# Second choices' code table made earlier and held as weights; first four row blocks transposed one at a time, with four unread products behind them

**Trace summary.** One profiled execution on the slowest core, in us unless ns is written; L12 is line 12 of the kernel. 1 busy time (PEld: TensorE's weight loads), 2 busy tenths in 40 slices (PEclk: granted clock), 3 DMA queues, 4 the chain that ended last, 5 costly groups with the idle time before them and its releaser, 6 DMA issues.

```text
span 1185.9 us, 16918 instructions
## 1 busy us (share of the span) xinstructions
PE 1115.9 (94%) x5771; PEld 968.2 (82%) x5771; DVE 806.5 (68%) x1474; ACT 430.6 (36%) x818; POOL 571.7 (48%) x427
## 2 busy tenths in 40 slices
PE   8999999999999999999995469999999999999996
PEld 5877888888888888887884358989898989999896
DVE  5578999589999999999567865444444444444443
ACT  5321222333233333332555512534444444444332
POOL 3201000377777777774340232666575657575722
PEclk9999999999999999999885558999999999999999
DMA  7110022442011110102432232653535444433322
GB/s 272 36 36 12 14 51 45 143 122 90 25 31 33 33 33 33 33 22 72 142 125 96 74 90 44 192 128 80 135 88 129 97 118 103 111 54 80 65 33 27
DMA packets 73841, 93.37 MB, mean 79 GB/s; under 512 B 5780, under 2 KB 61844, under 8 KB 73800
## 3 DMA queue, kind: packets, MB, share of 16 engines
q1 hardware_dynamic: 55784, 60.97, 16.6%
q0 software_dynamic: 18016, 31.86, 13.8%
HBM read 65.31 MB, written 23.31 MB: 75 GB/s over the span
## 4 chain that ended last, share of the span: by engine, by line
PE 76%; issue 12%; DVE 5%; ACT 3%; POOL 2%; DMA 1%; SPq 0%; DVEq 0%; POOLq 0%; ACTq 0%
PE ps L1518 28%; PE ps L1673 19%; PE ps L1689 12%; PE ps L1690 6%; PE ps L1429 3%; PE ps L1546 2%; PE ps L1652 2%; DVE arena_rounded L864 1%; ACT ps L810 1%; POOL hT_low L577 1%; PE ps L1569 1%; ACT qkv L759 1%; DMA arena<-in_w_qkv 1%; PE ps L1394 1%; PE ps L1450 1%
## 5 line engine op out<-in xcount | busy, mean ns | idle before, releaser
L1673 PE MATMUL ps<-arena_rounded,w_high 128*128 128x384 f32 (+1 forms) x768 | 212.3, 357 | 2.1 <-DVE arena_rounded L864 2.1
L591 POOL TENSOR_TENSOR kv_low<-arena,kv_high 128x512 fp32r<-128x512 f32 x128 | 185.7, 1481 | 41.2 <-ACT kv_high L657 41.2
L1518 PE MATMUL ps<-kv_high,toep_high 128*128 128x512 f32 (+1 forms) x512 | 193.1, 377 | 1.1 <-POOL kv_low L591 1.1
L1518 PE MATMUL ps<-kv_low,toep_high 128*128 128x512 f32 (+1 forms) x512 | 193.2, 377 | 0.0
L1518 PE MATMUL ps<-kv_high,toep_low 128*128 128x512 f32 (+1 forms) x512 | 192.4, 376 | 0.0
L1332 DVE SCALAR_TENSOR_TENSOR hidden_low<-ps,hidden_high 128x384 fp32r<-128x384 f32 (+1 forms) x192 | 115.6, 602 | 101.4 <-ACT hidden_high L833 101.1
L615 POOL DMA_INDIRECT out<-arena x80 | 126.2, 1578 | 107.3 <-DVE arena L864 99.9
L1673 PEld LDWEIGHTS ps<-arena_rounded,w_high 128*128 128x128 f32 x768 | 141.5, 191 | 13.3 <-issue 2.5
L833 ACT ACTIVATE hidden_high<-ps 128x384 fp32r<-128x384 f32 (+1 forms) x192 | 101.3, 528 | 128.1 <-PE ps L1673 128.1
L864 DVE TENSOR_TENSOR arena<-qkv 128x512 f32 (+1 forms) x128 | 133.4, 1099 | 5.9 <-DMA qkv<-arena 5.7
L1673 PE MATMUL ps<-arena_rounded,w_low 128*128 128x384 f32 (+1 forms) x384 | 137.3, 357 | 0.0
(11 more groups left out here) (213 smaller groups left out, 2023.5 us busy)
## 6 DMA issues: line engine op xcount, KB each, us to landing
arena<-ssm_scratch SPq DMA_DIRECT2D x32, 320.0 KB, 3.2
qkv<-in_w SPq DMA_DIRECT2D x16, 512.0 KB, 5.0
qkv<-in_w SPq DMA_DIRECT2D x8, 1024.0 KB, 8.9
arena<-in_u SPq DMA_DIRECT2D x7, 1024.0 KB, 6.3
row_scratch<-qkv SPq DMA_DIRECT2D x4, 1056.0 KB, 4.7
qkv<-arena SPq DMA_DIRECT2D x32, 128.0 KB, 2.4
row_scratch<-arena SPq DMA_DIRECT2D x4, 1024.0 KB, 6.4
out<-qkv SPq DMA_DIRECT2D x4, 1024.0 KB, 9.5
```

Source lines behind the costliest of these rows:

```text
L591: nc.gpsimd.tensor_tensor(kv_parts[s][1][:, quarter], kv_flat[s][:, quarter], kv_parts[s][0][:, quarter].bitcast(F32), ALU.subtract).then_ ...
L1518: last = mm(ps[:, 4 * s + g, (lo - 2 * g) * B * 64:BANK], toep_parts[s][a][:, o * P:(o + 1) * P], kv_parts[s][x][:, src], start=n == 0 and ...
L1673: last = mm(ps[:, f % 4, 0:width], w1_parts[q][a][:, dc * F + f * P:dc * F + (f + 1) * P], xeT_parts[x][dc][:, 0:width], start=dc == 0 and ...
```

**Starting point.**

| | before |
|---|---|
| median of 3 runs | 1184.23 us |
| profiled execution's own time | 1188.42 us |
| its span in the profile | 1185.9 us |
| mean granted TensorE clock | 0.953 |
| TensorE busy (share of the span) | 1115.9 us (94%) |
| VectorE busy | 806.5 us (68%) |
| GpSimd busy | 571.7 us (48%) |
| ScalarE busy | 430.6 us (36%) |

**Task.**

```python
probs = softmax(xf @ Wr)                          # 4096 tokens, 8 experts
topk_probs, topk_experts = top_k(probs, 2)        # first and second choice
for e in range(8):
    mask = topk_experts == e
    gate = sum(where(mask, topk_probs, 0))
    vals, idx = top_k(where(any(mask), gate, -inf), 1280)
    xe = xf[idx]                                   # rows gathered for expert e
    h = relu(xe @ W1[e]) @ W2[e]                   # 256 -> 1024 -> 256
    y = y.at[idx].add(vals[:, None] * h)
```

**Patch.** The codes of the second choices (two VectorE operations of 128x2240) are made before and behind the split of the first transposed rows, instead of after the first group's products; the first of them now reads the slots from PSUM. In the third list the codes are the weights and the lanes move, as in the first two, and the result is copied by ScalarE and transposed back, behind the first slice of the second group. The semaphore `code_psum` reaches 3 with that transposition. The first four gathered blocks have a semaphore each and are transposed block by block; behind them four products of 512 columns are made that nobody reads.

```diff
-FILL_FIRST, FILL_HEADS = 4, 24
+FILL_FIRST, FILL_HEADS, FILL_EXPERTS = 4, 24, 4
...
+                            first_in[j] if e == 0 and g == 0 else xe_in[g], 16)
...
+                    if ks is FIRST and g == 0:
+                        act.wait_ge(mark_psum, 3)
+                        copy(turned_marks[0][0:REST, :], ps[0:REST, 3, 0:P]).then_inc(mark_copied, 1)
...
-            def second_choices():
-
-                mark_blocks(code_of[1], slot_hi[:, 1], BLOCKS, LISTS)
-                mark_codes(code_of[1], code, BLOCKS, LISTS)
...
-                    if ks is FIRST and g == 0:
-                        second_choices()
...
+            mark_blocks(code_of[1], slot_hi_ps[:, 1], BLOCKS, LISTS)
             turned(0)
+            mark_codes(code_of[1], code, BLOCKS, LISTS)
             groups(0, FIRST)
...
-                    end = mm(ps[:, bank, 0:width], lanes(t), codes[:, t], start=t == 0, stop=t == TILES - 1)
-                end.then_inc(code_psum, 1)
+                    end = mm(ps[0:width, bank, 0:P], codes[:, t], lanes(t), start=t == 0, stop=t == TILES - 1)
                 end.then_inc(mark_psum, 1)
+
+            def turn_back(k, bank, width):
                 pe.wait_ge(mark_copied, k + 1)
+                transpose(ps[:, bank, 2 * P:2 * P + width], turned_marks[k % 2][0:width, :], ident[0:width, 0:width]).then_inc(code_psum, 1)
...
+                        if ks is FIRST and g == 1 and f == 1:
+                            turn_back(2, 3, REST)
...
-            transpose_rows(0, 0)
+            for t in range(NB[0]):
+                pe.wait_ge(first_in[t], 16)
+                for dc in range(DC):
+                    last = transpose(ps[:, 6 + dc, t * P:(t + 1) * P], x_rows[:, t, dc * P:(dc + 1) * P], ident[:])
+            last.then_inc(xeT_psum, 1)
+            pe.wait_ge(lanes_ready, 5)
+            for _ in range(FILL_EXPERTS):
+                mm(ps[:, 0, :], lane_second[:, 0, 0], lane_second[:, 0:2].rearrange("p t o n -> p t (o n)"), start=True, stop=True)
```

More of the change, by code:

```diff
@@ L327, in adaln_block @@
         xe_in = [sem(f"xe_in{g}") for g in range(GROUPS)]
+        first_in = [sem(f"first_in{j}") for j in range(NB[0])]
         xeT_psum, hid_psum, ye_psum, ye_part, ye_sum, ye_ready = (
@@ L605, in gather @@
                         qkv[:, 16 + j, D:WIDE], None, row_dram[:, :],
-                        bass.IndirectOffsetOnAxis(ap=from_row[:, column:column + 1], axis=0)).then_inc(xe_in[g], 16)
+                        bass.IndirectOffsetOnAxis(ap=from_row[:, column:column + 1], axis=0)).then_inc(
+                            first_in[j] if e == 0 and g == 0 else xe_in[g], 16)
             def add_rows(e, g):
@@ L1322, in rest_of_rows @@
                 dve.wait_ge(rest_copied, 1)
-                link(tt(code_rest[:, 0:REST], code_rest[:, 0:REST], ps[:, 3, 0:REST], ALU.add))
+                link(tt(code_rest[:, 0:REST], code_rest[:, 0:REST], ps[:, 3, 2 * P:2 * P + REST], ALU.add))
                 row_numbers(code_rest[:, 0:REST], BLOCKS, LISTS)
@@ L1625, in mark_rows, with of_first @@
                         pe.wait_ge(lanes_ready, t // 8 + 1)
-                    end = mm(ps[:, bank, 0:width], lanes(t), codes[:, t], start=t == 0, stop=t == TILES - 1)
-                end.then_inc(code_psum, 1)
[L1629 to L1633, removed]
+                    end = mm(ps[0:width, bank, 0:P], codes[:, t], lanes(t), start=t == 0, stop=t == TILES - 1)
                 end.then_inc(mark_psum, 1)
+            def turn_back(k, bank, width):
                 pe.wait_ge(mark_copied, k + 1)
-                transpose(ps[:, bank, 2 * P:2 * P + width], turned_marks[k][0:width, :], ident[0:width, 0:width]).then_inc(code_psum, 1)
+                transpose(ps[:, bank, 2 * P:2 * P + width], turned_marks[k % 2][0:width, :], ident[0:width, 0:width]).then_inc(code_psum, 1)
+            def of_first(t):
+                return lane_first[:, t]
             def of_second(t):
@@ L1641, in _ @@
             pe.wait_ge(codes_ready, 1)
-            mark_rows_turned(0, 4, code_0, BLOCKS, True)
+            mark_rows(4, code_0, of_first, BLOCKS, True)
+            turn_back(0, 4, BLOCKS)
             pe.wait_ge(codes_ready, 2)
-            mark_rows_turned(1, 5, code_of[0], REST, False)
+            mark_rows(5, code_of[0], of_first, REST, False)
+            turn_back(1, 5, REST)
             def transpose_rows(e, g):
-                pe.wait_ge(xe_in[g], 16 * NB[g] * (e + 1))
+                pe.wait_ge(xe_in[g], 16 * NB[g] * (e if g == 0 else e + 1))
                 for dc in range(DC):
```

**Effect.** Run time went down by 0.59%.

| | before | after |
|---|---|---|
| median of 4 runs | 1185.06 us (1183.21 to 1185.95) | 1177.7 us (1176.62 to 1179.34) |
| ratio after to before | | 0.9941, 95% interval 0.9928 to 0.9953 |
| profiled execution's own time | 1188.42 us | 1179.34 us |
| its span in the profile | 1185.9 us | 1176.8 us |
| TensorE busy | 1115.9 us | 1108.8 us |

The kernel is 7.4 us faster. In the kernel with the code operations put back, VectorE's sum is line 1343 (was 1340) and W2's first line 1692.

What follows compares the result with a forecast made beforehand. TensorE was taken to set the pace where the change acts. Gains of 6.9 to 8.5 us less give-backs, 7.7 - 1.2 - 1.7, made about 5 us net: 1179.3 us, range 1176.0 to 1182.3.

Steps and rivals of the forecast that it cites:

- TensorE sets the pace here: Where the change acts: TensorE paces the kernel, with three holes and a clock that falls after them.
- the hole with its slow clock: First group's W2 products: TensorE's 1.78 us stand goes, and with it 1.7 us lost at clock 0.77 over 7.50 us.
- the list at 1.4: Third list: 3.66 us before, estimated 2.2 with 70 columns as weights, so 1.4 us saved.
- the list's 2.2 us: Third list: estimated time with 70 columns as weights, against 3.66 us before.
- the transpositions one at a time: Opening: two transpositions instead of eight stand behind the last gather, 1.97 us at half clock; about 1.0 us saved.
- the load of expert 1's weights would end the second group: Second group: load issued when the list is done, now 1.2 us later; that is lost, and 1.7 us can't be won.
- The likeliest case: Whole kernel: 1179.3 us, net gain about 5 us; faster by over 0.2% given 0.84.
- The term for the first products' clock: Products after the opening: unread products raise the clock 2 to 5 us earlier, saving 1 to 2.6 us.
- the loss in the second group: Second group: 1.2 us lost to the later load, some 1.7 us to the clock falling again in a wait.
- about 3 us: Second group: expected wait for expert 1's weights, letting the clock fall again, some 1.7 us.

**Why the prediction was right, and where it missed.**

**The main cause.** The kernel took 1177.7 us instead of 1185.06, and most of these 7.4 us come from two places where TensorE stood still and ran slowly behind it. First, VectorE made the codes of the second choices between the first group's split and its first sum, and TensorE's third block of W2 products waited 1.78 us for that sum, then ran part of the way at half clock: the stage took 15.43 us before and 11.75 after. With the two operations put back alone the stage took 15.44 us, the hole of 1.78 was back, and the time rose from 1177.7 to 1181.2 us. Second, the first expert's first 48 products began at 1.2 GHz; with four unread products in the gap before them they ran at 2.4 GHz, 11.0 us instead of 13.6, in all five traces that have the unread ones. In the two kernels without them these products took 13.63 and 12.55 us, and the time was 0.8 and 2.6 us longer.

**What was right.** The forecast was 1179.3 us with a range of 1176.0 to 1182.3; 1177.7 came. It was made from a base of 1184.23 us, a gain of 4.9 us; beside the changed kernel the base measured 1185.06, and the gain was 7.4. So the forecast of the gain was 2.5 us short, and the shifted base makes the miss in the time look smaller. It said that TensorE sets the pace here and that what isn't given back reaches the end, and the rest of the program took 430.7 us before and 430.0 after. It had the hole with its slow clock at 1.8 + 1.7 (3.68 measured) and the list at 1.4 (1.47 measured). No row was given for the list's 2.2 us; the kernel before has one, its second list, which already had the new form and took 4.10 us at a clock of 0.50, so by estimate half of that at full clock. For the transpositions one at a time it had 1.0 us, and 0.98 was measured from the first gather to the first product, in part by luck: with the code operations put back that stretch was 1.30 us shorter than before (10.48 against 11.78), and the first code operation, now ahead of VectorE's split, took 0.2 to 0.3 us of it, a cost that the forecast left out.

**What was given back, and why.** The forecast said that the load of expert 1's weights would end the second group, because it is issued only when the third list is done, and "done" had moved behind a copy and a transposition back, 1.2 us by the forecast. It did: the load was issued 1.35 us behind the list's products instead of 0.19, ScalarE waited 3.52 us for the weights instead of 1.06, and TensorE 2.22 us instead of none. With the load issued at the end of the list's products, one semaphore changed, TensorE had no wait in that group, the group ran 14.62 us up to its third block instead of 17.11 (16.29 before, with 1.7 us of slow clock), and the kernel took 1173.5 us. With the list made in its old form (3.89 us instead of 2.03, but no transposition back) it took 1177.8 us, the same as with the whole change: as far as the times show, the faster form of the list was paid back by the later load.

**The terms that were mis-sized.** The likeliest case was 1.6 us too slow in the time and 2.5 short in the gain. The term for the first products' clock was given as 1 to 2.6 us, and the sum took its middle; the trace shows 2.63, the clock being at 1.00 from the first product on. That is 0.8 more. The other is the loss in the second group: 1.2 us of later load and another 1.7 of slow clock were taken off, 2.9 in all. It measured 2.09 in one profile (0.82 up to the third block and 1.27 in it) and 0.67 in a second profile of the same kernel (16.84 + 2.94 against 16.29 + 2.82), where the clock didn't fall behind the wait. The wait was 2.22 and 1.98 us where about 3 had been expected. The 1.7 us was thus charged as certain for something that happens in some executions. The rest of the 2.5 us lies in small differences: 0.2 in the W2 stage of the first group, and 0.64 behind the stretch, which has no cause on record. Whether the clock falls can't be read off the length of the hole: behind a hole of 1.78 us it fell in both kernels that have it in the first group, behind one of 2.22 us it fell in the second group, behind 1.83, 1.94 and 1.98 us in the same place it did not. The Trainium skill, page "TensorE: Matmul & The Clock Gate", section "Part 1: The HAM clock gate (the "warmup" mystery)", states that activity releases a clock that is slow by default, and that the watching runs free of the kernel, so that one and the same kernel has different numbers of slow products at its start from run to run. It says so of a kernel's start; carried over to a hole within the kernel, which is our inference, it makes both outcomes behind one hole possible. The two profiles agree with that: 4.09 and 2.94 us for the same block.

**What stays open.** The worth of the unread products in time: 0.8 us where they were taken out of the changed kernel, 2.6 where they were taken out of the kernel with the early load, each uncertain by more than 1 us; the traces show 1.6 to 2.6 for the stage itself. The transpositions were not put back alone, so what they saved rests on the traces. And why the load, issued early, needed 11.1 us from issue to use, and 12.6 issued late: expert 2's weights were issued 1.9 to 2.0 us behind it in both, while expert 1's gathers began 3.2 us behind the early load and 2.1 us behind the late one. In all eight traces the longer time goes with the nearer gathers, but no run moved the gathers alone.

**What to carry to other kernels.**

When a step is made to finish in two parts, look at everyone who waits for its end: here a load only needed the products to be done reading, but was tied to the later transposition, and that tie cost 3.8 us, half as much as the whole change won. The issue was only 1.2 us later; the rest came with it, as the load lost its start on the gathers, and in one of the four traces with the late load TensorE's wait was followed by a slow clock. Look for a hole of TensorE together with what follows it; the hole of 1.78 us cost 3.68 with the slow products behind it. A cheap filler in a gap that cannot be closed is worth trying where the products behind the gap run at half clock (here about 1 to 3 us for four products), and a slow clock that appears in one profile should be looked for in a second one before it is put in a sum.

**What the hardware showed that was not expected.**

- The same kernel in two executions: with waits of 2.22 and 1.98 us at the same place, the block behind took 4.09 us (granted clock 0.68) and 2.94 us (1.00).
- The clock can be up and lost again in a short gap. Without the unread products it stood at 1.00 during the last transpositions (0.44 us for two of them) and at 0.50 when the products began 2.5 us later.
- 32 products with 128 columns as weights and 70 columns moving past them took 3.50 us with TensorE busy all the time, and behind them the clock was below full (0.90 over the next 16.29 us; in the other kernel with this form it fell within them, 3.89 us at 0.89). 32 products with 70 columns as weights and 128 moving took 2.03 us at full clock, and in the six traces with them the clock stayed at 1.00 up to TensorE's wait for the load.
- A load issued 1.2 us sooner was there 2.7 us sooner. From issue to use it took 11.0 and 11.1 us where the next gathers began 3.2 us behind it, and 12.2 to 12.8 us in six traces where they began 2.1 us behind it.
- In two of the five traces with the unread products the clock was still at half speed when they began (four took 1.97 and 2.05 us), in three it was up (1.17 and 1.18 us); the 48 real products behind them took 10.99 to 11.03 us in all five, after gaps of 0.40 to 1.60 us.
